# Layer one's sums taken from x1 in SBUF instead of from the PSUM accumulator in place

**Trace summary.** The page is one execution under the profiler, slowest core; times in us unless marked ns, Lnnn a source line. Parts: engine busy times, 40 slices in busy tenths (PEclk is TensorE's granted clock), DMA queues, the critical chain, the costliest instruction groups (busy, mean ns, idle before and its releaser), DMA issues.

```text
span 2077.4 us, 27439 instructions
## 1 busy us (share of the span) xinstructions
PE 2039.6 (98%) x6876; PEld 1297.6 (62%) x6876; DVE 1985.8 (96%) x915; ACT 1698.3 (82%) x4942; POOL 1424.2 (69%) x832
## 2 busy tenths in 40 slices
PE   4999999999999999999999999999999999999999
PEld 2566666666666666666666666666666666666664
DVE  3999999999999999999999999999999999999992
ACT  2788888888888888888888888888888888888883
POOL 5677677777777777777777777767777777776431
PEclk9999999999999999999999999999999999999999
DMA  6787788788788787788788788787788788788750
GB/s 215 197 219 219 203 218 220 196 222 219 202 221 216 198 218 220 204 222 213 202 219 218 205 219 213 202 219 215 208 216 216 205 217 215 211 216 215 199 139 0
DMA packets 124048, 426.66 MB, mean 205 GB/s; under 512 B 25553, under 2 KB 25937, under 8 KB 115714
## 3 DMA queue, kind: packets, MB, share of 16 engines
q1 hardware_dynamic: 92562, 322.24, 52.9%
q0 software_dynamic: 31472, 104.25, 25.1%
HBM read 195.97 MB, written 12.60 MB: 100 GB/s over the span
## 4 chain that ended last, share of the span: by engine, by line
DVE 39%; issue 20%; PE 16%; DMA 13%; ACT 5%; SPq 4%; DVEq 2%; POOL 1%; ACTq 0%; POOLq 0%
DVE z L502 27%; PE ps L696 11%; DMA rot<-field_rows 11%; DVE z_low L463 6%; DVE z L454 4%; SPq L231 4%; PE ps L674 3%; ACT z_high L598 3%; DVE leftover L439 2%; ACT ps L566 1%; DMA z_parts<-leftover 1%; PE ps L787 1%; DMA fields<-field_rows 0%; DMA x_turned<-x 0%; POOL gathered L309 0%
## 5 line engine op out<-in xcount | busy, mean ns | idle before, releaser
L344 POOL TENSOR_TENSOR z_low<-z,z_high 128x2048 fp32r<-128x2048 f32 x128 | 593.8, 4639 | 265.9 <-ACT z_high L598 243.1
L598 ACT ACTIVATE z_high<-z 128x2048 fp32r<-128x2048 f32 x320 | 612.4, 1914 | 168.0 <-DVE z L502 167.9
L566 ACT ACTIVATE ps<-ps,b_sb 128x64 f32<-128x64 f32 x2048 | 599.8, 322 | 12.9 <-PE ps L696 8.3
L309 POOL DMA_INDIRECT gathered<-in_table,row_no x256 | 515.8, 2015 | 71.7 <-issue 65.2
L566 ACT ACTIVATION_READ_ACCUMULATOR ps<-ps,b_sb 128x1 f32 x2048 | 496.2, 242 | 0.0
L463 DVE TENSOR_TENSOR z_low<-z,z_high 128x2048 fp32r<-128x2048 f32 x192 | 468.9, 2442 | 14.5 <-ACT z_high L598 11.1
L674 PE MATMUL ps<-z,w_sb 128*128 128x512 f32 x1024 | 462.5, 595 | 5.9 <-ACT ps L566 4.4
L696 PE MATMUL ps<-z,w_sb 128*128 128x512 f32 x1024 | 462.0, 594 | 0.9 <-DVE z L502 0.9
L696 PE MATMUL ps<-z_high,w_high 128*128 128x512 f32 x1280 | 428.5, 456 | 0.0
L696 PE MATMUL ps<-z_low,w_high 128*128 128x512 f32 x1280 | 352.9, 397 | 2.6 <-POOL z_low L344 2.6
L696 PE MATMUL ps<-z_high,w_low 128*128 128x512 f32 x1280 | 350.8, 395 | 0.0
(11 more groups left out here) (58 smaller groups left out, 1323.4 us busy)
## 6 DMA issues: line engine op xcount, KB each, us to landing
rot<-field_rows SPq DMA_DIRECT2D x256, 512.0 KB, 6.7
x_arr<-x SPq DMA_DIRECT2D x128, 512.0 KB, 3.5
x_turned<-x SPq DMA_DIRECT2D x256, 256.0 KB, 4.4
zs<-z POOLq DMA_DIRECT2D x64, 1024.0 KB, 10.8
fields<-field_rows SPq DMA_DIRECT2D x63, 512.0 KB, 5.3
leftover<-field_rows SPq DMA_DIRECT2D x64, 256.0 KB, 7.0
z_parts<-leftover POOLq DMA_DIRECT2D x63, 256.0 KB, 6.7
field_rows<-gathered POOLq DMA_DIRECT2D x62, 128.0 KB, 4.0
```

The costliest lines, as they stand in the source:

```text
L309: pool.indirect_dma_start(gathered[:, j * D:(j + 1) * D], None, table, bass.IndirectOffsetOnAxis(ap=row_no[:, part, n:n + 1], axis=0)).the ...
L344: pool.tensor_tensor(z2_low[:, LOW_SLOT[p], :, :], z[:, SLOT2[p], :, :], z2_high[:, HIGH_SLOT[p], :, :].bitcast(F32), op=ALU.subtract).the ...
L566: last = act.activation(ps[rows, half, at:at + D], ps[rows, half, at:at + D], ACT.Relu, bias=bias[rows, :], accum_out=sums[rows, e:e + 1])
L598: act.activation(z2_high[:, HIGH_SLOT[p], :, :], z[:, SLOT2[p], :, :], ACT.Copy).then_inc(high_ready, 1)
```

**Old kernel.**

| what | value |
|---|---|
| median of 3 runs (lowest, highest) | 2078.6 us (2073.53, 2079.23) |
| the profiled execution | 2079.09 us, span 2077.4 us, mean granted clock 0.996 |
| busy share of the span | PE 98%, DVE 96%, ACT 82%, POOL 69% |
| the group L566, sums of both layers, ACTIVATE | 2048 times, 322 ns each |
| the group L566, accumulator reads | 2048 times, 242 ns each |
| start of an accumulator read to start of the next ACTIVATE, at 1007.35 us | 0.09 us |
| relu to x1, L559, at 1003.90 us | 1.10 us |

**Reference program.**

```python
e = jnp.stack([tbl_0[ids[:, 0]], ..., tbl_31[ids[:, 31]]], axis=1)   # 1024 x 32 fields x 64
def _cin_layer(h, h0, W, b):
    Wr = W.reshape(W.shape[0], Hn, Mn)
    x = jnp.einsum('bhd,bmd,ohm->bod', h, h0, Wr) + b[None, :, None]
    return jax.nn.relu(x)
x1 = _cin_layer(h0, h0, W1, b1)            # 128 outputs; h0 = e
next_hidden, direct1 = x1[:, :64], x1[:, 64:]
direct2 = _cin_layer(next_hidden, h0, W2, b2)
z = jnp.sum(jnp.concatenate([direct1, direct2], axis=1), axis=-1)    # over the 64 dims
h = jnp.concatenate([z, dense_ctx], axis=1)
h = jnp.maximum(h @ W_top1 + b_top1, 0.0)
...
```

**Modification.** Layer one's sums are now taken by 16 activations (Copy) that read `x1` in SBUF and write a scratch tile of 8 slots, `again1`, also in SBUF; before the slots are used a second time in a chunk, ScalarE waits for the first eight (`sum1_begun`). Relu of the next chunk waits for `sum1_done` on ScalarE, and TensorE's first matmul of the next layer one waits for `x1_ready` instead of `sum1_done`. Layer two's sums stay as they were.

```diff
+        again1 = sb("again1", [P, EX // 2, D])
...
                 act.wait_ge(mm1_done, 3 * (2 * i + k + 1))
                 if exists(i, k, 1):
+                    act.wait_ge(sum1_done, 2 * i + k)
                     for cp in range(2):
                         act.wait_ge(x1_arr_here[(k + 1) % 2][cp], (32, 64)[cp] * (i + (k + 1) // 2))
                 act.activation(x1[:], ps1[:].rearrange("p a n -> p (a n)"), ACT.Relu,
                                bias=b1_sb[:]).then_inc(x1_ready, 1)
...
-            def sum1_begin(i, k):
+            def sum1(i, k):
 
                 act.wait_ge(x1_ready, 2 * i + k + 1)
                 if exists(i, k, 1):
                     act.wait_ge(kept1, 2 * i + k)
-                relu_sums(ps1, b1_sb, sums1, slice(0, P), 0, EX // 2)
-
-            def sum1_end(i, k):
-
-                relu_sums(ps1, b1_sb, sums1, slice(0, P), EX // 2, EX).then_inc(sum1_done, 1)
+                for e in range(EX):
+                    last = act.activation(again1[:, e % (EX // 2), :], x1[:, e * D:(e + 1) * D], ACT.Copy,
+                                          accum_out=sums1[:, e:e + 1])
+                    if e == EX // 2 - 1:
+                        last.then_inc(sum1_begun, 1)
+                        act.wait_ge(sum1_begun, 2 * i + k + 1)
+                last.then_inc(sum1_done, 1)
                 act.wait_ge(sum1_done, 2 * i + k + 1)
                 act.activation(feat_b[:, bass.ds((2 * i + k) * EX, EX)], sums1[:], ACT.Copy).then_inc(kept1, 1)
...
             def pair1(i, k, j, end=False):
 
                 if j == 0 and exists(i, k, 1):
-                    pe.wait_ge(sum1_done, 2 * i + k)
+                    pe.wait_ge(x1_ready, 2 * i + k)
```

More of the change, by code:

```diff
@@ L165, in build @@
         x1_arr_here = [[sem(f"x1_arr_here{s}_{cp}") for cp in range(2)] for s in range(2)]
-        sum1_done, sum2_done = sem("sum1_done"), sem("sum2_done")
+        sum1_begun, sum1_done, sum2_done = sem("sum1_begun"), sem("sum1_done"), sem("sum2_done")
         kept1, kept2 = sem("kept1"), sem("kept2")
@@ L586, in sum2 @@
                 act.wait_ge(mm2_done, PAIRS2 * (2 * i + k + 1))
-                rows = slice(0, P)
-                relu_sums(ps2[k % 2], b2_sb, sums2, rows).then_inc(sum2_done, 1)
+                ps = ps2[k % 2]
+                for e in range(EX):
+                    half, at = divmod(e * D, HALF)
+                    last = act.activation(ps[:, half, at:at + D], ps[:, half, at:at + D], ACT.Relu, bias=b2_sb[:],
+                                          accum_out=sums2[:, e:e + 1])
+                last.then_inc(sum2_done, 1)
                 act.wait_ge(sum2_done, 2 * i + k + 1)
@@ L627, in phase @@
                     relu1(i, k + 1)
-                    sum1_begin(i, k + 1)
-                    sum1_end(i, k + 1)
+                    sum1(i, k + 1)
                 high(i, k, 7)
@@ L634, in _ @@
             act.wait_ge(dense_here, 48)
-            sum1_begin(0, 0)
-            sum1_end(0, 0)
+            sum1(0, 0)
             phase(0, 0)
```

**Forecast.** The prediction took TensorE and VectorE as both full, with ScalarE level with VectorE. The middle stop adds 62 x 0.12 = 7.4 us, less 0.5 at the start, giving about 2085.5 us; predicted 2086, range 2073 to 2108.

**Outcome.** The kernel needs nearly the same time, 0.3% less.

The kernel after takes 2069.3 us (median of 8 runs, 2067.4 to 2074.9) against 2077.2 us (8 runs of the kernel before). The ratio is 0.997, 95% interval 0.9957 to 0.9983. The execution that was profiled took 2074.89 us, the slowest of the eight.

What follows compares the result with a forecast made beforehand.

Steps and rivals of the forecast that it cites:

- TensorE's wait on the sums is not a steady wait and gives at most 0.5 us: At the start, TensorE's 4.43 us wait on layer one's sums shortens, but its later wait for the negated tile grows.
- ScalarE's block is level with VectorE, so its length decides: On ScalarE between relu and tile 7's high part: a longer block of sums moves VectorE's start on the low part.
- VectorE's idle 0.17 us in a chunk absorbs a part, so 0.12 of 0.22 us reaches the period: On VectorE, each chunk: idle time absorbs part of the stop's 0.22 us; the rest, 62 x 0.12, adds 7.4 us.
- Sixteen pairs, each an activation and its accumulator read, go at the same 0.29 us from SBUF: In ScalarE's layer-one block: the pace stays 0.29 us a pair, as issue and the accumulator's read seem to set it.
- The stop in the middle costs 0.22 us net: In ScalarE's block: the new stop costs 0.41 us instead of 0.09, less 0.05 as it resets the lengthening reads.
- If the pass from SBUF is fast, the time merely stays at 2078 us: Strongest opposing case, ScalarE's block: a pair faster than 0.276 us pays for the stop; faster overall was given 0.08.
- A pair dearer by 0.03 us adds 0.5 us to a chunk and ends near 2108 us: Opposite case, ScalarE's block: dearer pairs from SBUF lengthen each chunk, giving the range's upper end; slower overall was given 0.50.

**Why the prediction was wrong.**

The forecast was 2086 us, a little slower, in a range from 2073 to 2108 us; measured were 2069.3 us against 2077.2, a ratio of 0.997 (0.9957 to 0.9983).

**The main cause.** The gain comes from ScalarE's block of layer-one sums, which fell from 4.97 to 4.20 us, and not from TensorE's earlier release. Before, the block ended just too late for what ScalarE does next, the high part of tile 7, and VectorE started its low part of that tile 0.14 us after it was free, in place of 0.03. VectorE has almost no other idle time to make that up, so its later work came late too, with it the leftover, the product of half size whose parts for TensorE a DMA completes. TensorE's weight loads waited for these parts for 7.5 us in 17 chunks, and 0.9 us after the change. The period of a chunk fell from 31.09 to 31.02 us, 4.6 us over 61 chunks. Two runs show it from either side. The kernel before with two of the sixteen sums left out, still in PSUM and with TensorE waiting for their end, takes 0.996 of the time before (0.9947 to 0.9974). The kernel after with six more activations in the block takes 1.0167 (1.0151 to 1.0183), though TensorE waits for relu alone. The steady state of the two traces gives 4.6 us of the 7.9 between the medians.

**Step by step.**

- *TensorE's wait on the sums is not a steady wait and gives at most 0.5 us.* Right, within what the intervals can tell. With that wait alone put back the kernel takes 0.9978 of the time before (0.9968 to 0.9987), and its period is 31.01 us. At the start the release brings TensorE's first matmul of the next layer one from 45.88 to 40.83 us, and it then waits 6.40 us for the negated tile in place of 0.53 us. In the profiled execution the start came out 1.2 us later than before all the same: the matmuls of layer two's first whole pair took 6.58 us and not 5.24, and the mean granted clock from 35 to 65 us was 0.77 and not 0.83. This belongs to the execution and not to the release: three other kernels in which TensorE waits for relu alone have as long a wait there (6.08 to 6.85 us), and in them that pair takes 3.59 to 4.04 us at a granted clock of 0.87 to 0.89.
- *ScalarE's block is level with VectorE, so its length decides.* Right, and the main point. With ScalarE's stretch from relu to the copy of the sums at 5.33 us the low part starts at once; at 6.05 us it is 0.03 us late; at 6.14 (before) 0.11 us; at 6.76 and 6.81 us it is 0.76 and 0.81 us late, and the period 31.67 and 31.71 us.
- *VectorE's idle 0.17 us in a chunk absorbs a part, so 0.12 of 0.22 us reaches the period.* Mis-sized. That idle time was for the most part the wait for this very high part (0.14 us a chunk from the end of VectorE's product before it, the leftover, to the low part, of which 0.03 us are there also when nothing is late), so it could absorb nothing. Two longer blocks passed nearly all on: 0.67 us more gave 0.62 us in the period, and 0.62 us more gave 0.58.
- *Sixteen pairs, each an activation and its accumulator read, go at the same 0.29 us from SBUF.* This is the step that failed, and the forecast slowdown went with it. They took 0.24 us, which takes 0.8 us off a chunk, where the forecast took nothing off and added 0.22 us for a stop. Two effects went into it, one against the other: with Relu and its bias kept, a pair from SBUF takes 0.33 us, 0.04 more than in PSUM, and Copy without a bias takes 0.09 us off (which of function and bias does it was not tried apart). The pace was not set by issue and the accumulator's read, as the prediction had it: that read starts 0.09 us before the next activation in each of these kernels, and it is the time from the activation's start to that read that differs: 0.20 us (Relu in PSUM), 0.24 (Relu from SBUF) or 0.15 (Copy from SBUF). The Trainium skill, "ScalarE: Activation LUTs", section "What ACT_TABLE_LOAD costs", states that each 128x1 pointer operand of an activation, such as a bias, adds about 93 ns; the records agree, 335 ns with the bias and 243 ns without. The same page, in "Step-by-step: what each stage is for", says that ScalarE writes to PSUM with less latency than to SBUF; the traces here change source and destination together, and agree in the sign, 0.29 against 0.33 us.
- *The stop in the middle costs 0.22 us net.* Mis-sized. The cost of the stop at the end, 0.41 us, was carried over to the middle. The middle one took 0.22 us from the read to the next activation where 0.09 us pass without it, 0.13 us in all; the one at the end fell from 0.41 to 0.31 us. With the pairs this adds up: 4.97 - 0.80 + 0.13 - 0.10 = 4.20 us for the block. The activations' records do not lengthen over this block, 0.24 us but for 0.26 in the first of each half, so there was nothing for it to reset; in PSUM they do lengthen, but the distance between pairs stays 0.29 us from first to last, so a reset would have won nothing there either.
- *If the pass from SBUF is fast, the time merely stays at 2078 us.* The way to the other side was named, with 0.276 us for a pair as its threshold, but its end was set too high, as TensorE was taken to be full already. It was busy for 299.85 of 300 us by its matmuls, while its chunk takes 31.01 us when nothing holds it up and took 31.09. The 0.08 us between them could be won, and the change won it. The Trainium skill, "Perfetto Trace Analysis", section "Identifying the Most-Contended Engine", warns that the matmuls' busy share is not a good measure of how close TensorE is to its limit and names FLOP utilization and the busy share of weight loads in its place. The traces agree as far as they go: the weight loads' busy time rose from 191.87 to 192.62 us in the same 300 us, where the matmuls' had read full before.
- *A pair dearer by 0.03 us adds 0.5 us to a chunk and ends near 2108 us.* Borne out in size, by one run: at 0.33 us, 0.04 dearer, the period grew by 0.62 us, and the kernel took 2113.8 us against 2074.9 for the kernel before on the same chip. The figure of 2108 us left out the stop in the middle, though the same prediction priced it.

Of the 16.7 us between forecast and result, 1.4 us is the base: the forecast started from a median of 2078.6 us (3 runs), where 8 runs give 2077.2.

**What bounds the kernel after.** TensorE. The chain that ended last is 95% its own, and VectorE now follows it: its product for tile 5, which needs the place that layer one's second pair of matmuls frees, starts 2.25 to 2.27 us after the product for tile 4 in most chunks. The like step from tile 6 to 7 takes 2.20 us, and so did mostly the step from 4 to 5 before. That fits with ScalarE's stretch from relu to the copy giving the same period to within 0.02 us at 5.5 us (two sums left out) and at 5.3 us.

**What stays open.** The block has two followers, the high part of tile 7 and, behind it, the parts of the leftover, which a DMA completes for TensorE. With the high part alone moved ahead of the last four sums in the kernel before, the time was 0.9987 of it (0.9978 to 0.9997), a part of the gain or all of it, and the period in the one profiled execution did not fall (31.10 us), in the main since the DMA landed late in three chunks. What share each follower has was not told apart. The steady state of the profiled executions gives 4.6 us, the medians differ by 7.9 us and the interval reaches from 3.5 to 8.9 us. What sets the spread between executions of one kernel was not tried, but the traces point to the start: TensorE's matmul on the leftover's parts of the third chunk comes between 85.6 and 90.9 us in the eight profiled executions, and latest in the two with the lowest granted clock from 35 to 65 us (0.77 and 0.83, against 0.85 to 0.89).

The same kernel with three more activations behind the sixteen took 0.9977 of the time before (0.9966 to 0.9988), no more than without them. This does not speak against the main cause: its stretch from relu to the copy was 6.05 us, 0.09 us under that of the kernel before, and its TensorE ran faster, 0.915 us for four split matmuls in place of 0.931, so that its period of 30.99 us was set by the other engines. Why TensorE ran faster there is open.

**What to carry to other kernels.**

A change made to free one engine often acts through another whose work it rewrites: price every instruction whose form changes (function, bias operand, source, destination) by rows of the new form, or leave it wide open in the range. Where two engines tie, 0.1 us in a block is the whole difference, and the gain is capped by the next engine's own period, which is read from the distance between its repeated instructions and not from its busy share. A stop between instructions is not priced by a stop elsewhere: the same kind of stop took 0.41 us behind a block in PSUM, 0.31 us behind one from SBUF and 0.22 us in the middle of that.

**What the runs showed of the hardware.**

- An activation of 128x64 with an accumulator read goes, from one pair's start to the next, at 0.24 us (Copy, SBUF to SBUF), 0.29 us (Relu with a bias tile, PSUM in place) and 0.33 us (Relu with a bias tile, SBUF to SBUF).
- In PSUM the activations' records lengthen over a block from 0.29 to 0.37 us at a constant distance of 0.29 us; from SBUF they stay at 0.24 or 0.33 us (0.26 or 0.35 in the first of each half).
- A stop of ScalarE on its own earlier work took 0.22 us from the accumulator read to the next activation in the middle of a block from SBUF, and from it to the copy of the sums 0.41 us at the end of a block in PSUM and 0.31 us at the end of one from SBUF, against 0.09 us without a stop.
- Two kernels with three or six more activations behind the sixteen, and a tile in SBUF for them, ran TensorE's split matmuls at 0.915 and 0.916 us for four, the six others at 0.931 us, all at a granted clock that reads 1.00 in the steady state.
